# Linear attention through K'X in place of K'V, queries normalised transposed, and a plain fp32 down projection

## The diff under test

Linear attention no longer forms V. Each chunk forms K'X (step kx, with a column of ones beside X for the key sums), transposes it (kT), multiplies by Wv (kv), and that by Wo (M), so that the output is q by M. The normaliser is made transposed: ScalarE spreads the key sums into a 128x128 matrix (ks), one plain fp32 matmul gives the normaliser of every token on all the rows of its head (nq), and VectorE takes the reciprocal of that 128x512 tile and scales q with it; q is split after that (qh). The experts' down projection is one plain fp32 matmul for each block of rows, on weights that are not split, loaded by a DMA of their own (ed) into five buffers, and hT is not split. The written order is new throughout; it ends with the mix steps ahead of the last two y steps.

```diff
 PE, steps of a chunk
-                elif kind == "oT":
-                    w.on("dve", ("o", s[1], NT - 1))
-                    last = transposes(to, o, s[2])
+                elif kind == "kx":
+                    for t in range(NT):
+                        left = [k[a][:, t, s[2] * P:(s[2] + 1) * P] for a in range(2)]
+                        nc.tensor.matmul(to[:, 0:XA], left[0], xa[:, t, :], start=t == 0, stop=False)
+                        nc.tensor.matmul(to[:, 0:D], left[0], xa_lo[:, t, :], start=False, stop=False)
+                        last = nc.tensor.matmul(to[:, 0:XA], left[1], xa[:, t, :], start=False, stop=t == NT - 1)
+                elif kind == "kT":
+                    for c in range(DC):
+                        for p in range(CP):
+                            at = c * CW + p * P
+                            last = nc.tensor.transpose(to[:, at:at + P], kx[:, p, c * P:(c + 1) * P], ident[:])
                 elif kind == "kv":
-                    for t in range(NT):
-                        for a in ((0, 1) if t < NT - 1 else (1, 0)):
...
                     for p in range(CP):
+                        at = slice(p * P, (p + 1) * P)
+                        last = products(to[:, at], lambda a, c: chunk_weight(a, s[1], PIECES.index("v"))[:, c, at],
+                                        lambda b, c: kT[b][:, c, at], DC)
+                elif kind == "M":
+                    for p in range(CP):
+                        last = products(to[:, p * D:(p + 1) * D], lambda a, _: kv[a][:, p, :],
+                                        lambda b, _: chunk_weight(b, s[1], PIECES.index("o"))[:, p, :], 1)
+                elif kind == "nq":
+                    w.on("act", ("q", s[1], s[2]))
+                    w.on("act", ("ks", s[1]))
+                    last = nc.tensor.matmul(to, sums[:, s[2], :], q[:, s[2], :], start=True, stop=True)
 PE, down projection
-                    w.on("dve", ("hT", j))
-                    w.on("dve", ("ws", j, 2))
-                    last = products(to[:, 0:D], lambda a, c: hT[a][j % 2][:, c, :], lambda b, c: down(b, j)[:, c, :], IC)
+                    w.on("act", ("hT", j))
+                    pe.wait_ge(down_in[j % DOWNS], 16 * (j // DOWNS + 1))
+                    for c in range(IC):
+                        last = nc.tensor.matmul(to[:, 0:D], hT[j % 2][:, c, :], down(j)[:, c, :], start=c == 0, stop=c == IC - 1)
 ACT
+                elif kind == "ks":
+                    for p in range(CP):
+                        last = copy(sums[:, p, :], same[:], scale=kx[:, p, D:D + 1])
+                elif kind == "qh":
+                    last = copy(qT[s[1] % 2][0][:, s[2], :], q[:, s[2], :])
 DVE
+                elif kind == "nq":
+                    if s != ("nq", 0, 0):
+                        w.on("dve", ("nq", s[1], 0) if s[2] else ("nq", s[1] - 1, 1))
+                    link(nc.vector.reciprocal(rnorm[:], src))
+                    last = nc.vector.scalar_tensor_tensor(q[:, s[2], :], rnorm[:], MOST, q[:, s[2], :], ALU.min, ALU.mult)
+                elif kind == "qh":
+                    last = rest(qT[s[1] % 2][1][:, s[2], :], q[:, s[2], :], qT[s[1] % 2][0][:, s[2], :])
-                elif kind == "hT":
-                    j = s[1]
-                    last = rest(hT[1][j % 2], src.rearrange("p (c s) -> p c s", c=IC), hT[0][j % 2])
 the written order, its end
-    G ws xj q dn put U kh q ws hT jT G ew o o put U put ws ws dn hT put ws o G U o hT dn put dn put back back oT oT y
-    back mix back y mix mix fin mix fin
+    put hT ew G nq ra ed U ed put dn dn ed ed put put ws hT put jT G U W ws dn put G U hT qh hT dn put dn put q kv nq
+    M back back qh mix back back mix mix mix y fin y fin
```

More of the change, by code:

```diff
@@ L36 @@
 HC = CW // LD
-VW = LD + 1
+XA = D + 2
+MOST = 1e6
 FH, FD = 16, 16
@@ L60 @@
 BACK_AFTER = NB - 3
+DOWNS = 5
 LOW_ON_DVE = (0, 5, 6, 7)
@@ new lines @@
+    W part part q ra W kx part W kx kT W k vf part kv k stack part ks part part q nq part kx stack S qh nq part E M q
+    S qh E kx part ks S kT stack stack T T E nq T q S T ra ra AV E nq T W S qh T AV ra T E T W AV S T T E W AV k S T T
+    ra E k AV W S T T E AV kx S E T AV kx S T E T q S T AV E kv S qh T xb T E AV T S T AV E kT AV ks S T T ra ew E M T
+    S T AV T y E S T ra AV E y S W T T AV E nq AV W S T ra T T E W T ra q S AV E k T W S T AV T ra E k AV W ed S T T E
+    T kv S AV ra T E nq S T AV T E M S T qh E AV T T q ra S E AV T S qh W T ra AV ra E T T kx S AV T E S W T ra E W AV
@@ new lines @@
+    T kx S AV T T E T S E AV T ks AV k S T kT zero E T k S T E AV nq kv AV T T T T foT ws q qh AV AV q ws ed kx foT ra
+    nq M qh kx ed yf yf ks rms y ew base xm y W ra ra W q mT nq W mT k W k W ra nq logits qh kT W top kx kx rank q
+    scatter scatter scatter k scatter kv kT scatter ra ks ra base qh q scatter k ra scatter nq scatter M W xj kv kx W
+    qh xj nq kx q xj ra qh tails M ws q kT y y ks jT W jT nq G W U xj jT ws xj G ed nq U ew ws ws places ew k kv hT ws
+    xj G jT ed ws hT ew ew xj qh dn U ws ew ra xj G ws ed jT ra xj U jT dn M hT ws G U ew ws dn jT ws hT hT G ws ws
@@ L97, in order @@
     steps = {
-        **{s: [(s,)] for s in ("ln0", "ln1", "xb", "zero", "rms", "xm", "logits", "top", "rank", "tails", "places")},
+        **{s: [(s,)] for s in ("ln0", "ln1", "xb", "xh", "zero", "rms", "xm", "logits", "top", "rank", "tails", "places")},
         **{s: [(s, t) for t in tiles] for s in ("xn", "xs", "wf")},
@@ L105, in order @@
         "W": [("W", c, j) for c in chunks for j in range(len(PIECES))],
-        **{s: [(s, c, n) for c in chunks for n in range(2)] for s in ("k", "v", "q", "kv", "oT")},
-        "kh": [("kh", c) for c in chunks],
+        **{s: [(s, c, n) for c in chunks for n in range(2)] for s in ("k", "kx", "q", "nq", "qh")},
+        **{s: [(s, c) for c in chunks] for s in ("ks", "kT", "kv", "M")},
         **{s: [(s, n, half) for half in range(2) for n in range(TOP)] for s in ("back", "mix")},
-        "o": [("o", c, t) for c in chunks for t in tiles],
         "y": [("y", n, half) for n in range(CH // 2) for half in range(2)],
@@ L115, in order @@
         "scatter": [("scatter", n, t) for n in range(TOP) for t in tiles],
-        "ws": [("ws", j, n) for j in range(NB) for n in range(3)],
-        **{s: [(s, j) for j in range(NB)] for s in ("ew", "xj", "jT", "G", "U", "hT", "dn", "put")},
+        "ws": [("ws", j, n) for j in range(NB) for n in range(2)],
+        **{s: [(s, j) for j in range(NB)] for s in ("ew", "ed", "xj", "jT", "G", "U", "hT", "dn", "put")},
     }
@@ L140, in takes_part @@
         return s[2] % GP == GP - 1
-    if s[0] == "o" and e == "dve":
-        return s[2] % 2 == 1
     if s[0] == "W":
@@ L211, in program @@
         raw_r = sb("raw_r", [P, DC, E])
-        further = sb("further", [P, EALL], F32R)
+        h_both = sb("h_both", [P, 2, IC, P])
         WrT = parts("WrT", [P, DC, E])
@@ L226, in program @@
         tokens = sb("tokens", [P, 3 * NT * D + NT * XW])
-        o, fo, xn = (tokens[:, n * NT * D:(n + 1) * NT * D].rearrange("p (t d) -> p t d", t=NT) for n in range(3))
+        fo, xn = (tokens[:, n * NT * D:(n + 1) * NT * D].rearrange("p (t d) -> p t d", t=NT) for n in (1, 2))
+        q = tokens[:, 0:NT * D].rearrange("p (c s) -> p c s", c=CP)
         x_rows = tokens[:, 3 * NT * D:].rearrange("p (t d) -> p t d", t=NT)
@@ L259, in chunk_weight @@
             return Wa[a][:, at:at + PW].rearrange("p (c n) -> p c n", c=DC)
[L262 to L277, removed]
+        k = [t[:] for t in parts("k", [P, NT, CW])]
+        kT = [t[:] for t in parts("kT", [P, DC, CW])]
+        rnorm = sb("rnorm", [P, S])
+        sums = sb("sums", [P, CP, P])
+        hT = [h_both[:, n] for n in range(2)]
+        xa = sb("xa_hi", [P, NT, XA], F32R)
+        xa_lo = sb("xa_lo", [P, NT, D], F32R)
+        kx = sb("kx", [P, CP, XA])
+        kv = parts("kv", [P, CP, P])
+        same = sb("same", [P, P])
+        qT_even = parts("qT", [P, CP, S])
+        qT = [[t[:] for t in qT_even], [t[:, 0:2].rearrange("p n c d -> p (n c d)").rearrange("p (c s) -> p c s", c=CP) for t in F]]
         stack = [sb("qstack", [P, HP * S], F32R), sb("kstack", [P, HP * S], F32R)]
@@ L296, in block_weight @@
         def block_weight(a, j, n):
[L298 to L302, removed]
+            at = (2 * (j % 2) + n) * EW
+            return stack[a][:, at:at + EW].rearrange("p (c n) -> p c n", c=2)
         def raw_weight(j, n):
@@ L308, in gate_up, with down @@
             return block_weight(a, j, n)
-        def down(a, j):
-            flat = block_weight(a, j, 2).rearrange("p c n -> p (c n)")
-            return flat.rearrange("p (c n) -> p c n", c=IC)
+        downs_own = sb("downs", [P, 2, EW])
+        downs = [raw_e0[:, 2 * EW:EALL], pv[:, 2 * EW:EALL], downs_own[:, 0], downs_own[:, 1], raw_e[2][:, 2 * EW:EALL]]
+        def down(j):
+            return downs[j % DOWNS].rearrange("p (c n) -> p c n", c=IC)
         xj = xn2
@@ L355, in program @@
```

(161 more changed lines are left out.)

58 lines of the change are left out of this document (15 added, 43 removed), and 4 rows, old and new, of the table ENGINES.

## The program it belongs to

```
xn  = layernorm(x)                                   # (512, 256) a core
# L0_attn: linear attention, 32 heads of 64
q, k, v = relu(xn @ Wq), relu(xn @ Wk), xn @ Wv      # each (512, 2048)
kv  = k^T v per head;  key_sum = k.sum over tokens
out = (q kv) / clip(q . key_sum, 1e-6)
a   = out @ Wo + bo
# L0_ffn: causal softmax attention, 16 heads of 16, then a mixture of experts
f   = xn + softmax_attention(rmsnorm(xn)) @ Wo
m   = rmsnorm(f);  top 2 of 8 experts by m @ Wr^T
moe = sum over chosen e of share_e * (silu(m Wg_e) * (m Wu_e)) @ Wd_e     # inner size 512
return x + a + f + moe
```

## The kernel as it stood

| | before |
|---|---|
| median of 3 runs (range) | 315.84 us (315.67 to 319.16) |
| profiled execution: time, span of the slowest core | 314.13 us, 311.9 us |
| granted TensorE clock of that core | 0.971 |
| TensorE (PE) busy | 283.3 us, 91% |
| VectorE (DVE) busy | 257.9 us, 83% |
| ScalarE (ACT) busy | 198.1 us, 64% |
| GpSimd (POOL) busy | 70.3 us, 23% |

### Its profile

How to read it: one execution, slowest core, us unless ns; L and a number is a source line. 1 busy time by engine, 2 the same in 40 slices (tenths; PEclk the granted TensorE clock), 3 DMA queues, 4 the chain that set the end, 5 groups by cost and what they waited for, 6 DMA issues and landing times.

```text
span 311.9 us, 5764 instructions; the slowest of 8 cores (303.0 to 311.9 us)
## 1 busy us (share of the span) xinstructions
PE 283.3 (91%) x2253; PEld 254.3 (82%) x2253; DVE 257.9 (83%) x536; ACT 198.1 (64%) x381; POOL 70.3 (23%) x85
## 2 busy tenths in 40 slices
PE   0899899979999998999999959999999999999973
PEld 0698878767798888898999959878989999898872
DVE  3999857998959879888998857899879998998824
ACT  2665446778738986776354355688769688896420
POOL 6014000135000430010030731003422313641220
PEclk9999969999999999999997987999999999999999
DMA  6887993035100398211025337965997787681024
GB/s 161 207 225 201 271 245 110 2 101 157 82 0 2 78 188 118 80 36 34 2 65 241 110 116 178 346 208 194 309 334 261 208 299 278 219 314 61 17 92 145
DMA packets 23131, 49.09 MB, mean 157 GB/s; under 512 B 6240, under 2 KB 15456, under 8 KB 20800
## 3 DMA queue, kind: packets, MB, share of 16 engines
q1 hardware_dynamic: 19840, 22.10, 28.7%
q0 software_dynamic: 3264, 26.63, 24.2%
HBM read 40.02 MB, written 8.70 MB: 156 GB/s over the span
## 4 chain that ended last, share of the span: by engine, by line
PE 59%; DVE 15%; ACT 13%; SPq 4%; DMA 4%; issue 2%; another core or an unknown queue 1%; DVEq 0%; ACTq 0%
PE ring L585 47%; ACT sc L770 6%; DVE minus_max L1038 4%; SPq L404 3%; DMA kstack<-stack_store 3%; ACT pv L770 3%; DVE pv L1042 3%; PE ring L648 2%; PE ring L753 2%; PE ring L594 2%; PE ring L683 2%; ACT kq_hi L770 1%; DMA tokens<-x 1%; PE ring L692 1%; PE ring L651 1%
## 5 line engine op out<-in xcount | busy, mean ns | idle before, releaser
L531 POOL TENSOR_TENSOR Wa_lo<-raw_a,Wa_hi 128x512 fp32r<-128x512 f32 x16 | 21.8, 1368 | 128.9 <-ACT Wa_hi L770 128.9
L585 PE MATMUL ring<-Wa_hi,xT_hi 128*128 128x256 f32 x128 | 39.2, 306 | 3.3 <-DVE Wa_lo L922 3.3
L770 ACT ACTIVATE sc<-ring,minus_max 128x512 f32<-128x512 f32 (+3 forms) x64 | 30.3, 526 | 12.3 <-DVE minus_max L1038 11.8
L585 PE MATMUL ring<-Wa_lo,xT_hi 128*128 128x256 f32 x128 | 37.2, 291 | 0.0
L585 PE MATMUL ring<-Wa_hi,xT_lo 128*128 128x256 f32 x128 | 37.0, 289 | 0.0
L770 ACT ACTIVATE pv<-ring 128x512 f16<-128x512 f32 (+4 forms) x68 | 28.3, 450 | 11.1 <-PE ring L692 8.8
L770 ACT ACTIVATE kq_hi<-ring 128x512 fp32r<-128x512 f32 x32 | 19.2, 600 | 18.0 <-PE ring L585 16.6
L1042 DVE TENSOR_TENSOR pv<-ring,pv 128x512 f16<-128x512 f32 (+3 forms) x64 | 29.0, 483 | 1.5 <-ACT pv L770 1.3
L585 PEld LDWEIGHTS ring<-Wa_hi,xT_hi 128*128 128x128 f32 x128 | 25.7, 201 | 4.0 <-DVE Wa_lo L922 3.5
L573 POOL DMA_INDIRECT y_places<-sc,number_of x15 | 20.4, 1358 | 33.3 <-ACT sc L770 31.2
L1038 DVE TENSOR_REDUCE minus_max<-ring 128x2 f32<-128x1024 f32 (+3 forms) x32 | 26.1, 816 | 1.6 <-PE ring L686 1.4
(11 more groups left out here) (237 smaller groups left out, 909.9 us busy)
## 6 DMA issues: line engine op xcount, KB each, us to landing
raw_a<-wa SPq DMA_DIRECT2D x32, 256.0 KB, 5.8
raw_e<-we POOLq DMA_DIRECT2D x3, 1536.0 KB
pv<-we POOLq DMA_DIRECT2D x3, 1536.0 KB
tokens<-we POOLq DMA_DIRECT2D x2, 1536.0 KB, 11.9
x_places<-zeros SPq DMA_DIRECT2D x1, 1920.0 KB, 15.4
xn<-x_places SPq DMA_DIRECT2D x15, 128.0 KB, 5.8
stack_store<-raw_e SPq DMA_DIRECT2D x12, 128.0 KB, 3.0
qstack<-stack_store SPq DMA_DIRECT2D x2, 768.0 KB, 7.2
```

What stands on the lines that cost most here:

```text
L531: last = nc.gpsimd.tensor_tensor(chunk_weight(1, c, j).rearrange("p c n -> p (c n)"), raw_a[:, j, :], chunk_weight(0, c, j).rearrange("p c ...
L585: last = nc.tensor.matmul(to, left(a, c), right(b, c), start=n == 0, stop=n == len(pairs) - 1)
L770: return nc.scalar.activation(to, src, func, **kw)
```

## On the chip

Slower: a run takes 11.7% more time than it did.

The changed kernel takes 351.15 us (median of 10 runs, 348.55 to 358.01) against 313.93 us for the kernel before (10 runs beside it). The ratio is 1.117, 95% interval 1.112 to 1.123: slower by 37 us. The profiled execution took 351.2 us, span 349.5 us. In some executions of any of these kernels one die runs at a lower clock and takes longer: the times given are medians of all runs, the ratios are of the undisturbed runs alone.

What follows compares the result with a forecast made beforehand. TensorE was taken as the bound, at 281 us, with VectorE near it at 257 to 276; gains of some 2 us on TensorE and about 2 at the end, mostly eaten by hold-ups behind reciprocals, left 311 us, range 300 to 323.

Steps and rivals of the forecast that it cites:

- VectorE's reciprocal costs by the column: Normaliser on VectorE: 6 to 8.5 ns a column, so 3.2 to 4.4 us for 512 columns, 51 to 70 us for 16.
- VectorE's sum: VectorE's whole work: 91 us removed, about 39 us of splits and scalings and 51 to 70 us of reciprocals added; 257 to 276 us.
- its other terms: VectorE's work besides the reciprocals: 91 us removed, splits and scalings of about 39 us added (kT, M, kv, nq, qh).
- TensorE's small gain: TensorE's matmuls: 9 us saved over 8 chunks, 7 us lost in the down projection, only some 2 us gained.
- the new order would spread it: Small steps held back behind long reciprocals on VectorE: the new order can spread this, as the experts give up 28.6 us there.
- The strongest way to the other side: Each of 16 reciprocals on VectorE stalls TensorE for 1 us, which gives about 326 us.
- The chance of 0.23 for slower: Whole kernel: chance 0.23 of slower by over 2%, against 0.4 for faster by over 2% and 0.37 for within 2%.
- The plain fp32 term: A plain fp32 matmul costs four rounded ones on TensorE; the down projection goes from 12 to 16 units, 7 us lost.
- The end, with mix ahead of y: End of the kernel, with mix ahead of y: gains about 2 us more.
- The stretch of 90 us that was read as the softmax stage: Softmax stage: TensorE idles 6 of 90 us, read as a sign that TensorE bounds the kernel.

## Looking back

### Why the prediction was wrong

The main cause of the slowdown is the reciprocal of the transposed normaliser: 16 instructions of 128x512 on VectorE, 3.35 us each, 53.6 us in all. With a copy in their place the kernel took 318.2 us, 1.010 of the kernel before, where the changed kernel is at 1.117. Sixteen such reciprocals put into the old kernel, with nothing else of the change, made it 1.171 of its time. About two thirds of the loss are waits of TensorE (60.6 us idle against 38.3 with the copies), one third is a lower clock behind the waits.

- That VectorE's reciprocal costs by the column was seen, and rightly sized: 3.2 to 4.4 us for 512 columns from two small ones of 0.169 and 0.203 us, measured 3.35 us. The old kernel took reciprocals of 8 columns, one number for each token and head. The new, transposed form repeats each number over the 64 rows of its head and takes 512 columns each time, so 16 reciprocals have 64 times the columns.
- VectorE's sum lay in its range: 257 to 276 us expected, 265.5 measured. With the measured 53.6 us of reciprocals the same sum gives 260, so its other terms were some 6 us low.
- The step that failed is what followed from that sum. The prediction took TensorE's busy time for the time of the kernel, VectorE's sum near it, and priced the hold-up of small steps behind each reciprocal at no more than TensorE's small gain: the new order would spread it, it would "eat most of the gain", and 311 us would be left. Neither engine's sum bounds this kernel; VectorE ended at 76% busy. What counts is the single block of 3.35 us on an ordered list, and the hold-up, with the lower clock behind it, cost 34 us. Behind it stand row maxima and lo parts of 0.3 to 1.2 us that other engines wait for. A row maximum whose scores were ready at 61.9 us started at 64.16, behind a reciprocal, and TensorE idled 2.47 us. With the 16 reciprocals moved behind the handing on of the scaled q, on data that no step reads, the kernel took 364.9 us, 1.166 of the kernel before: the work of others on VectorE's list is enough for the loss.
- Two smaller paths add to it in the changed kernel. The scaled q comes late to ScalarE, which at 42 us waited 2.30 us for it and then had a table to load before the exponential, and to the last y step. And the reciprocal holds the bank of PSUM that it reads, for which the products of later q steps waited 4.2 us. With the reciprocals behind the scaled q that wait is 0.6 us and the loss is no smaller.
- The strongest way to the other side was the right mechanism with a stall of 1 us a reciprocal, 326 us. Measured against the copy it was 34 us over 16, 2.1 us each: 2.7 us (2.2 to 3.3) for the 7 in the softmax stage, 1.6 us (1.1 to 2.1) for the other 9. A reciprocal takes 2.67 us more than a copy, so in the softmax stage little of it was hidden: by the traces 1.8 us each as waits of TensorE, the rest through its clock. The chance of 0.23 for slower was far too small where the reciprocals' own sum was 51 to 70 us, and how much of it would be hidden rested on no row.
- A part was not foreseen at all: the clock. The changed kernel was granted 0.936 to 0.950 of TensorE's clock, the one with copies 0.973 to 0.993. The same 2,017 matmuls were busy 288.9 us against 276.5, 12.4 of the 34.7 us between the two spans, and busy time by clock is the same in both (270.4 and 270.1). At the end TensorE idled 4.53 us and then ran products of 256 columns 0.22 us apart in place of 0.12.
- The plain fp32 term was rightly sized: a plain product of 256 columns takes 0.43 us where a rounded one takes 0.12, so the estimate of four to one (0.48) was a little high, and the down projection lost 15 x (1.73 less 1.37 to 1.42), some 5 us, not 7. The Trainium skill, "FP8 and Floating Point Precision", section TensorE Precision Notes, says that true FP32 takes 4 passes through the array; the trace has 3.6 times the time of one rounded product. One block of rows left out of the projection left the changed kernel at 346.5 us, no gain that its interval can show, but with the copies in place leaving it out took 1.6% off.
- TensorE's gain was there, larger than the 2 us expected: 276.5 us busy with copies against 283.3 before, about 5 of the 7 us at equal clock. It was lost again in waits, 38.3 us idle against 28.6. The scores' wait for the exponential alone went from 4.4 to 11.0 us. Which of the new order and the new steps makes those was not tried.
- The end, with mix ahead of y, was to save 2 us. That came: from the last product to the end of the span it is 3.4 us, 5.3 before. But the last y step now stands behind a chain of normaliser, reciprocal, scaling and split. TensorE waited 4.53 us for it (1.7 before, 2.0 with the copies), and its 48 products took 7.9 us (5.9 before, 7.5 with the copies).
- The stretch of 90 us that was read as the softmax stage, 100 to 190 us, holds only the last 50 us of it; over 48 to 150 us TensorE idled 7 of 102 us, so the reading came out near by luck.

### What to carry to other kernels

On an engine that works through an ordered list, price a step by its longest single instruction too, not by the engine's sum alone: ask what short work stands behind it, and whether another engine waits for that. When a layout is transposed or broadcast to make one step cheaper, count the elements of every other step that now runs on the repeated form; take the reciprocal of the distinct numbers before they are spread (which was not tried here). Idle gaps of 2 to 5 us on TensorE can cost more than their length, as its clock can be lower behind them.

### What the runs showed of the hardware

- VectorE's reciprocal took 203 ns on 8 columns and 3,351 ns on 512: 6.25 ns a column. Subtractions of 512 and 1,024 columns took 685 and 1,219 ns, 1.04 ns a column: the reciprocal is six times slower, and the same from PSUM (3,351 ns) and from SBUF (3,353 ns). The Trainium skill, "VectorE: DVE Perf Modes", section "First, the fixed hardware budget", says that it is done by iterative-divide operations with a repeat count of 8. If each repeat cost as much as a plain column, an estimate from that page, the slope would be eight times that of a subtraction; measured it is six times, and the measurement decides.
- A plain fp32 matmul shows as two records in the profile, and four of 256 columns took 1.73 us from start to start of what follows.
- TensorE's granted clock sank when VectorE held it up: 0.94 to 0.95 with the 16 reciprocals, 0.91 to 0.92 with them behind the copies, 0.95 to 0.98 with 9 of them, 0.97 to 0.99 with copies alone, in the same order of steps. Behind idle gaps of 4.5, 2.4 and 2.0 us products of 256 columns started 0.21 to 0.22 us apart at first and 0.12 later; behind one of 1.2 us 48 of them took 5.9 us, 0.12 each.
